# Pair products turned on VectorE, and one 512-column matmul for the high weights of t2 and t3

**Profile.** One profiled execution on the slowest core, in us unless ns is written; L12 is line 12 of the kernel. 1 busy time (PEld: TensorE's weight loads), 2 busy tenths in 40 slices (PEclk: granted clock), 3 DMA queues, 4 the chain that ended last, 5 costly groups with the idle time before them and its releaser, 6 DMA issues.

```text
span 615.0 us, 18176 instructions
## 1 busy us (share of the span) xinstructions
PE 564.8 (92%) x8145; PEld 538.5 (88%) x8145; DVE 214.7 (35%) x493; ACT 239.6 (39%) x507; POOL 396.9 (65%) x421
## 2 busy tenths in 40 slices
PE   0997269989999899999999999999999999999997
PEld 0675269978899899999999999999999999999997
DVE  6764535632341333232333134133413232213111
ACT  1773524543432343243434243244424342424232
POOL 5777777777777777777777777777777777200000
PEclk9999669999999999999999999999999999999999
DMA  6655647995349343754367434933394437400420
GB/s 128 159 115 120 166 80 228 339 341 125 53 71 309 58 54 55 249 134 56 52 161 223 54 54 75 307 55 53 54 283 98 56 53 205 146 3 1 173 102 2
DMA packets 35604, 77.66 MB, mean 126 GB/s; under 512 B 8140, under 2 KB 24028, under 8 KB 30740
## 3 DMA queue, kind: packets, MB, share of 16 engines
q0 software_dynamic: 13312, 27.29, 27.3%
q1 hardware_dynamic: 21496, 49.01, 23.1%
q10 hardware_dynamic: 720, 0.21, 0.2%
HBM read 68.08 MB, written 8.40 MB: 124 GB/s over the span
## 4 chain that ended last, share of the span: by engine, by line
PE 44%; POOL 40%; issue 13%; DMA 1%; ACT 1%; DVE 1%; DVEq 0%
POOL gathered L510 40%; PE acc L743 36%; PE unit L799 3%; PE bank L782 3%; DMA gathered<-table,row_of 1%; PE bank L757 1%; PE unit L813 1%; ACT feats L679 1%; ACT h L650 0%; DVE feats L518 0%; ACT acc L651 0%; DVE feats L517 0%; ACT h L647 0%; DVE h L572 0%; DVE prods L525 0%
## 5 line engine op out<-in xcount | busy, mean ns | idle before, releaser
L510 POOL DMA_INDIRECT gathered<-table,row_of x416 | 396.2, 952 | 129.7 <-issue 126.5
L743 PE MATMUL acc<-h,wt 128*128 128x256 f32 (+1 forms) x2232 | 299.0, 290 | 2.1 <-DVE h L572 1.7
L743 PEld LDWEIGHTS acc<-h,wt 128*128 128x128 f32 x2232 | 277.9, 191 | 8.5 <-DVE h L572 2.5
L650 ACT ACTIVATE h<-acc,bias 128x256 fp32r<-128x256 f32 (+1 forms) x104 | 51.0, 490 | 236.9 <-PE acc L743 236.9
L572 DVE TENSOR_TENSOR h<-acc,h 128x256 fp32r<-128x256 f32 (+1 forms) x104 | 46.2, 445 | 272.5 <-ACT acc L651 257.9
L743 PE MATMUL acc<-x,wt 126*128 126x256 f32 (+2 forms) x768 | 99.0, 287 | 1.4 <-DVE x L557 1.3
L743 PEld LDWEIGHTS acc<-x,wt 126*128 126x128 f32 (+2 forms) x768 | 95.0, 194 | 2.2 <-DVE x L557 1.7
L782 PE MATMUL bank<-eye,gathered 128*128 128x128 f32 x416 | 53.4, 278 | 15.5 <-ACT feats L679 12.4
L782 PEld LDWEIGHTS bank<-eye,gathered 128*128 128x128 f32 x416 | 46.4, 142 | 19.3 <-issue 15.2
L799 PEld LDWEIGHTS unit<-feats 128*27 128x27 f32 x4096 | 43.8, 106 | 19.5 <-issue 8.2
L799 PE MATMUL unit<-feats 128*27 128x26 f32 x4096 | 52.0, 194 | 9.4 <-issue 7.0
(11 more groups left out here) (49 smaller groups left out, 193.4 us busy)
## 6 DMA issues: line engine op xcount, KB each, us to landing
wt<-split_t SPq DMA_DIRECT2D x21, 1024.0 KB, 6.7
raw<-w_t SPq DMA_DIRECT2D x17, 512.0 KB
split_t<-wt SPq DMA_DIRECT2D x8, 1024.0 KB, 10.4
wt_fourth<-split_t SPq DMA_DIRECT2D x8, 1024.0 KB, 6.0
gathered<-table,row_of POOLq DMA_INDIRECT x416, 3.4
raw<-w_d SPq DMA_DIRECT2D x1, 512.0 KB
feats<-xT SPq DMA_DIRECT2D x4, 104.0 KB
rows<-idx SPq DMA_DIRECT2D x1, 208.0 KB, 2.7
```

The source lines that it names most:

```text
L510: nc.gpsimd.indirect_dma_start(gathered[:, t % SLOTS, c, :], None, table, bass.IndirectOffsetOnAxis(row_of[:, t, c:c + 1], 0)).then_inc(ga ...
L650: nc.scalar.activation(parts[0], source, ACT.Relu, bias=b)
L743: mm = nc.tensor.matmul(result, strip[0:height, a, k, :], given[0:height, b, k, :], start=(n == 0 and (a, b) == (0, 0)), stop=(n == len(bl ...
```

**Timings so far.**

- time, median of 3 runs: 616.38 us (615.44 to 616.72)
- profiled execution, span: 615.0 us
- TensorE matmul busy: 564.8 us (92%)
- GpSimd busy: 396.9 us (65%), the rest of its time up to 526 us is issue
- ScalarE, VectorE busy: 239.6 us (39%), 214.7 us (35%)
- chain that ended last, by engine: PE 44%, POOL 40%, issue 13%
- idle of the flips before: 15.5 us, 12.4 of it for ScalarE's copy of flipped rows
- eviction, ScalarE's first step (h) and VectorE's (h): 490 ns and 445 ns in the mean
- gathers: first starts at 4.57 us; 3.4 us from issue to landing

**Computes.**

```python
fm = emb_table[jnp.arange(26)[None, :], cat_idx]      # 2048 x 26 x 128
h = relu(dense_x @ Wd1 + bd1)                         # 13 -> 512
h = relu(h @ Wd2 + bd2)                               # 512 -> 256
dense = relu(h @ Wdf + bdf)                           # 256 -> 128
Z = concatenate([fm, dense[:, None, :]], axis=1)      # 2048 x 27 x 128
S = einsum('bie,bje->bij', Z, Z)
interactions = S[:, iu, ju]                           # the 351 pairs i < j
x = concatenate([interactions, dense], axis=-1)       # 479
x = relu(x @ Wt1 + bt1)                               # -> 1024
x = relu(x @ Wt2 + bt2)                               # -> 1024
x = relu(x @ Wt3 + bt3)                               # -> 512
x = relu(x @ Wt4 + bt4)                               # -> 256
return sigmoid(x @ Wo + bo)
```

**Change tried.** The pair products of a tile are no longer copied out and regrouped by TensorE: VectorE turns them with 32x32 transposes straight from PSUM into rows (14 instructions a tile, each step waiting for the one before), and each tile has its own stack of 3 transposes. In t2 and t3 the two matmuls with the high weights become one of 512 columns, over the high and the low input side by side, into a whole accumulator bank; its two halves are added on eviction, by a ScalarE copy to `cross` with the bias and a VectorE add back into PSUM, ahead of the two steps that make the high and the low half. The steps of the second tile of the next part come at later strips. The indices' layout and the order of the rows of t1's weights follow. The diff, cut to its core:

```diff
+SHORT, LONG = [2] + list(range(3, 15)), [1] + list(range(15, FEATS))
+ONE = 0
+SHORT_AT, LONG_AT = 1, P
+PLACE = {m: at + sum(group[:n]) for group, at in ((SHORT, SHORT_AT), (LONG, LONG_AT)) for n, m in enumerate(group)}
+SHORT_END, LONG_END = SHORT_AT + sum(SHORT), LONG_AT + sum(LONG)
+COLUMNS = LONG_END + J
+
+X_COLUMNS = [slice(LONG_AT, LONG_AT + P), slice(LONG_AT + P, LONG_END), slice(ONE, SHORT_END)]
+X_HEIGHTS = [c.stop - c.start for c in X_COLUMNS] + [E]
...
-def regroups(part):
-    return [("regroup", part, 0), ("regroup", part, 1)]
-
-
-def stacks(part):
-    return [[("dense", part), ("stack", part, 0)], [("stack", part, 1)]]
+def stacks(part, k):
+    return [("dense", part)] * (k == 0) + [("stack", part, k)]
...
-    steps += features(part, 0) + piece("t3") + features(part, 1) + regroups(part) + sum(stacks(part), [])
+    steps += features(part, 0) + stacks(part, 0) + piece("t3") + features(part, 1) + stacks(part, 1)
...
-NEXT_AT = [(6, 8, 9, 10, 11, 12, 14, 14, 15, 16, 17, 18, 19, 19, 20, 21) for _ in PARTS]
-
-NEXT_AT[0] = (9, 10, 12, 13, 14, 15, 16, 16, 17, 18, 18, 19, 20, 20, 21, 22)
+def next_at(number):
+
+    first = (6, 8, 9, 10, 11, 12, 13) if number else (9, 10, 12, 13, 14, 15, 16)
+    at = (16, 15, 16, 17, 18, 18, 19)[number]
+    return first + (at, at, at + 1, at + 2, at + 3, at + 4, at + 6)
+
+
+NEXT_AT = [next_at(number) for number in range(len(PARTS) - 1)]
...
-    steps = [[s] for s in features(following, 0) + features(following, 1) + regroups(following)] + stacks(following)
+    steps = [one for k in range(2) for one in [[s] for s in features(following, k)] + [stacks(following, k)]]
...
+def merged(step):
+
+    return step[0] == "strip" and step[2] in ("t2", "t3")
...
-        stacks_in = [unit[:, b].rearrange("p (h w) -> p h w", h=2) for b in range(2)]
+        stack_in = unit[:, 0, 0:3 * P].rearrange("p (k w) -> p k w", k=3)
...
-        products = [unit[:, u, 0:UNIT * CATS].rearrange("p (g i) -> p i g", i=CATS) for u in range(2)]
+        products = unit[:, :, 0:UNIT * CATS].rearrange("p u (v m) -> p m u v", m=CATS)
...
-                    for height, k, given in stacked(step):
-                        final_low = nc.vector.tensor_tensor(x[height, 1, k, :], given,
-                                                            x[height, 0, k, :].bitcast(F32), ALU.subtract)
-                    final_low.then_inc(low_y, 1)
+                    cols = tile_columns(step)
+                    nc.vector.tensor_tensor(x[:, 1, 0:3, cols], stack_in, x[:, 0, 0:3, cols].bitcast(F32),
+                                            ALU.subtract).then_inc(low_y, 1)
...
+                    if merged(step):
+                        main = result_at(step, now["acc"])
+                        dve.wait_ge(cross_read, now["merged"] + 1)
+                        nc.vector.tensor_tensor(main, main, cross[:], ALU.add).then_inc(acc_summed, 1)
...
-                    if with_bias(step):
+                    if with_bias(step) or merged(step):
...
-                            for to, given in bank_copies(kind, n, number % BANKS):
-                                final_copy = nc.vector.tensor_copy(to, given)
-                            final_copy.then_inc(even_bank_read, 1)
+                            nc.vector.tensor_copy(*bank_copy(n, number % BANKS)).then_inc(even_bank_read, 1)
...
-                if kind == "pair" and step[3:] == (0, 1):
+                if kind == "pair" and step[3:] == (1, 1):
+                    tile = now["unit"] // 2
                     dve.wait_ge(unit_done, now["unit"] + 1)
-                    nc.vector.tensor_copy(unit_target(step[2], 0), products[0]).then_inc(even_unit_read, 1)
+                    if tile:
+                        dve.wait_ge(stack_done, tile)
+                    else:
+                        dve.wait_ge(rows_set, 1)
+                    for n, (few, many) in enumerate(zip(SHORT, LONG)):
+                        if n:
+
+                            dve.wait_ge(rows_step, (len(SHORT) - 1) * tile + n)
+                        if n == 0:
+                            for m in (few, many):
+                                final_turn = nc.vector.transpose(rows[:, PLACE[m]:PLACE[m] + J], products[:, m - 1])
+                        else:
+                            step_out = PLACE[many] - PLACE[few]
+                            to = bass.AP(rows[:].tensor, PLACE[few], [[COLUMNS, P], [step_out, 2], [1, J]])
+                            final_turn = nc.vector.transpose(to, products[:, few - 1:many:many - few])
+                        if n < len(SHORT) - 1:
+                            final_turn.then_inc(rows_step, 1)
+                    final_turn.then_inc(rows_made, 1)
...
                     act.wait_ge(stack_done, now["stack"] + 1)
-                    for height, k, given in stacked(step):
-                        final_high = nc.scalar.activation(x[height, 0, k, :], given, ACT.Copy)
-                    final_high.then_inc(stack_high, 1)
+                    nc.scalar.activation(x[:, 0, 0:3, tile_columns(step)], stack_in, ACT.Copy).then_inc(stack_high, 1)
...
                     source = result_at(step, number)[0:height]
                     b = bias[:, column:column + 1]
-                    if with_bias(step):
+                    if merged(step):
+
+                        nc.scalar.activation(cross[:], acc[:, number % ACCS, 1, :], ACT.Identity, bias=b
+                                             ).then_inc(cross_read, 1)
+                        act.wait_ge(acc_summed, now["merged"] + 1)
+                    if with_bias(step) or merged(step):
...
-                if kind == "pair" and step[3:] == (1, 1):
-                    act.wait_ge(unit_done, now["unit"] + 1)
-                    nc.scalar.activation(unit_target(step[2], 1), products[1], ACT.Copy).then_inc(odd_unit_read, 1)
...
+                        last = n == len(blocks) - 1
+                        if merged(step):
+
+                            nc.tensor.matmul(acc[:, now["acc"] % ACCS], strip[:, 0, k, :], given[:, :, k, :],
+                                             start=(n == 0), stop=False)
+                            mm = nc.tensor.matmul(result, strip[:, 1, k, :], given[:, 0, k, :], start=False, stop=last)
+                            continue
...
-                    if kind == "regroup":
-
-                        pe.wait_ge(even_unit_read, upto(now["unit"], odd=False))
-                        pe.wait_ge(odd_unit_read, upto(now["unit"], odd=True))
...
-                            pe.wait_ge((even_unit_read, odd_unit_read)[u], now["unit"] // 2)
-                        if now["stack"] and step[2] == 0:
-
-                            pe.wait_ge(low_y, stack_split(step[1], u))
+                            pe.wait_ge(rows_made, now["unit"] // 2)
+                            if u == 0:
+
+                                pe.wait_ge(low_y, stack_split(now["stack"] - 1))
                     for v in range(half * UNIT // 2, (half + 1) * UNIT // 2):
                         for s in range(S):
                             one = feats[:, u * UNIT + v, s, :]
                             mm = nc.tensor.matmul(unit[J * s:J * s + FEATS, u, v * CATS:(v + 1) * CATS],
-                                                  one, one[:, 0:CATS], start=True, stop=True)
+                                                  one, one[:, 1:FEATS], start=True, stop=True)
                     if half == 1:
                         mm.then_inc(unit_done, 1)
...
                 if kind == "stack":
-                    if step[2] == 0:
-                        pe.wait_ge(rows_set, 2)
-                        pe.wait_ge(even_bank_read, upto(now["bank"], odd=False))
-                        pe.wait_ge(odd_bank_read, upto(now["bank"], odd=True))
-                    groups = CHUNK // S
-                    cols = (slice(0, HEAD), slice(HEAD, COLUMNS))[step[2]]
-                    height = cols.stop - cols.start
-                    for s in range(S):
-
-                        mm = nc.tensor.transpose(stacks_in[step[2]][0:height, :, s * groups:(s + 1) * groups],
-                                                 rows[:, s, cols], eye[:])
+                    pe.wait_ge(rows_made, now["stack"] + 1)
+                    for k, cols in enumerate(X_COLUMNS):
+                        mm = nc.tensor.transpose(stack_in[0:X_HEIGHTS[k], k, :], rows[:, cols], eye[:])
                     mm.then_inc(stack_done, 1)
```

More of the change, by code:

```diff
@@ L28, with row_of_x @@
 SLOTS = 2
[L31 to L43, removed]
+SHORT, LONG = [2] + list(range(3, 15)), [1] + list(range(15, FEATS))
[6 more added lines that the diff above has]
+X_HEIGHTS = [c.stop - c.start for c in X_COLUMNS] + [E]
+def row_of_x(block, row):
     if block == 3:
         return PAIRS + row
-    if block == 2 and row == TAIL:
+    if row >= X_HEIGHTS[block]:
+        return PAIRS + E
+    at = X_COLUMNS[block].start + row
+    if at == ONE:
         return PAIRS + E + 1
```

(86 more changed lines are left out.)

**Outcome.** New time over old: 1.082, so slower.

The changed kernel takes 668.89 us (median of 4 runs, 661.66 to 672.01) against 615.91 us (615.09 to 616.72) for the kernel before: a ratio of 1.082, 95% interval 1.076 to 1.088. By the medians it is 53.0 us slower. The ratio leaves out the slowest run of the four (672.01 us, counted as slow), which is also the one profiled: its span is 670.1 us, against 615.0 before.

What follows compares the result with a forecast made beforehand. TensorE and GpSimd's gathers were taken to bound the kernel; new waits take back most of TensorE's 26 us. At the end, 6 us won and 4 us less work, against 3 us more exposed, leave 7 us: 609 us, range 599 to 623.

Steps and rivals of the forecast that it cites:

- TensorE and the gathers are nearly level: Steady parts: TensorE takes 65.6 us a part, GpSimd's 52 row gathers of a part 65.3 us, so both share the pace.
- only until the gathers bind again: Steady parts: TensorE's savings bring a part to 62.4 us, but count only down to the gathers' 65.3 us.
- The transposes take 2.5 to 4 us a tile: VectorE's 14 transposes a tile, in 13 chained steps, estimated from a small copy's 193 ns at 2.5 to 4 us.
- One to two microseconds of idle TensorE a tile: Before a tile's stack: only one t2 strip, 2.9 us, covers the transposes, so 1 to 2 us idle takes back most gain.
- The forecast's own worse case: Transposes cost 4 us or more a tile, stalls 5 us or more a part: part 68 us, kernel some 625; slower 0.26.
- where I had 3.2: TensorE's savings, together 26 us, expressed per part: 3.2 us, before the new waits.
- Fourteen microseconds from the regroups: TensorE loses the 104 regroup transposes, claimed to save 14.1 us.
- Ten microseconds from the 512-column matmuls: In t2 and t3 one 512-column matmul (227 ns) replaces two of 256 (120 ns each): 13 ns in 768 places, 10 us.

**Why the prediction was wrong.**

I forecast 609 us, faster with a chance of 0.66, in a range of 599 to 623 us. The kernel took 668.89 us, 53.0 us more than the 615.91 us before.

**The main cause.** The stack of a tile can't start until VectorE has made 14 chained transposes, 3.7 us from the first to the last, and the new strip numbers leave TensorE little or nothing to do meanwhile. TensorE is idle 37.7 us ahead of the 16 stacks (1.5 us before), and behind these waits t1 of the last five parts starts at half its clock. With nothing changed but the strip numbers, so that four strips (three in the first part) lie between the second tile's last pairs and its stack, and two between the first tile's, the kernel took 621.59 us: 47 of the 53 us are the place of the steps. With TensorE kept busy through the wait by matmuls whose result nobody reads it took 653.56 us: about 15 of those 47 are the clock, about 32 the waits.

**TensorE and the gathers are nearly level.** This was the start of the forecast, and right for the kernel before: 65.6 us a part on TensorE against 65.3 for GpSimd's gathers. In the changed kernel a part took 75.1 us on TensorE, and the gathers waited 25.9 us for buffers. The expectation that savings would count "only until the gathers bind again" never came into play.

**The transposes take 2.5 to 4 us a tile.** Right: 12 of 250 ns and 2 of 192 ns, with the hand-over between the chained steps, took 3.73 us (530.04 to 533.77).

**One to two microseconds of idle TensorE a tile, and nothing behind them.** This is the step that failed. It was worked out for the first tile, where one t2 strip lies between the last pairs and the stack, and there it held: 1.79 us in the part at 499 us. It was carried over to the second tile without counting its places. A part has 22 strips, numbered 0 to 21. With `at` at 18 or 19, as for the last three parts, the last pairs (`at + 4`) and the stack (`at + 6`) both fall behind the last strip, so nothing lies between them: the wait was 3.83 us, and another 0.74 us for x, since t1 comes next and needs it at once. In the first part nothing lies between them for either tile, and both waits were 4.07 us. The numbers were in the diff. Added up, 1 to 2 us for 16 tiles are 16 to 32 us, and 37.7 were measured, so the waits alone explain only a part of the miss; the rest is what the sum had at nothing (the clock, 15 us, and the wait for x, 5.0 us) or with the wrong sign (the 512-column matmuls, below). The forecast's own worse case, stalls of 5 us or more a part, comes nearest, but without the clock it ended at 625 us, and its chance of 0.26 was too little.

**The clock.** It was missing from the sum altogether. The profile page of the kernel before already showed the granted clock down to six tenths in the first part, behind waits of TensorE. In the changed kernel it stood at 0.50, the 1.2 GHz level, from 535 to 544 us, behind idle times of 3.83 and 0.74 us, and 60 matmuls of t1 took 9.7 us there instead of 7.3. The Trainium skill, "TensorE: Matmul & The Clock Gate", section "HAM oscillation — how this bites in real kernels", tells of a loop in which a wait for data comes back in every round and makes TensorE start each round at the low clock. This trace agrees for t1 of the last five parts in the profile, which start so behind waits of 1.59 to 3.84 us; t1 of the second part, behind 1.58 us, did not.

A late part adds up so: 1.8 us at the first stack, 3.8 at the second, 0.7 for x, 4.1 for the clock (75.1 us against 71.0 with the wait filled) make 10.4; the part became 9.5 us longer. By this sum about 1 us a part is all that the removed work gave back, where I had 3.2.

**Fourteen microseconds from the regroups.** Too much. 14.1 us is their busy time, in which they overlap. In the chain of the kernel before, the 13 regroups of a part take 1.42 us, so some 11 us in all eight parts:

```profile
486.13 1.42 PE bank L782 x13
```

**Ten microseconds from the 512-column matmuls.** Wrong in size and then in sign. I took 227 ns for one of 512 columns from a run of them in the dense layers. In t2 the pair of one 512 and one 256 takes 0.352 us, as these starts show (from the run with this matmul alone added to the kernel before), against 0.360 for three of 256: 8 ns a place and 6 us in all.

```profile
578.15 0.40 PE L761 MATMUL acc<-h,wt 128*128 128x512 f32 x1
578.38 0.28 PE L763 MATMUL acc<-h,wt 128*128 128x256 f32 x1
578.50 0.40 PE L761 MATMUL acc<-h,wt 128*128 128x512 f32 x1
```

With the 512-column matmul and its longer eviction alone put into the kernel before, it took 624.26 us, 8 us more than without: the eviction goes through VectorE twice and frees the accumulator later (waits of 1.4 us in the first part where VectorE also splits weights; they explain 3.7 of the 8 us, the rest is open). With t2 and t3 put back in the changed kernel it took 661.81 us, 7 us less.

**What stays open.** With the strip numbers alone changed the kernel is still 0.8% slower than before (0.6 to 1.1%). With t2 and t3 put back on top of that it was 618.86 us (0.1 to 0.9% slower), and instead with the first part's stack behind its weight pieces 617.65 us (0.2% faster to 0.5% slower). The last pair of runs can't be told apart, so how these last microseconds divide between the longer eviction and the start isn't settled. The traces, one execution each, point to the start. In all six with VectorE's transposes the first part's two stacks wait 7.9 to 8.1 us together, t1 begins at 92.7 to 96.0 us (89.1 before, 88.8 with the merged matmuls alone), and the granted clock from 90 to 105 us is 0.56 to 0.77 (0.89 and 1.00). Up to the flips of the second part's first tile the three with the new strip numbers take 110.4 to 114.7 us, against 106.5 before; from there to the end 501.8 to 505.0 us, against 508.5. So the change, given room, does win a few microseconds behind the start, and loses them at it; no run took that start away.

**What to carry to other kernels.**

When work moves from one engine to another in a woven schedule, write out, for every place in the list, what the first engine has left to do until the result is due; an average over places hides the one where nothing is left. A wait on TensorE may cost more than its length, since the work behind it can run at half the clock: look at the granted clock by stretch, and test it by filling the wait with matmuls whose result nobody reads. An operation that saves matmuls but passes an accumulator through an engine twice can be paid for when the accumulator is wanted again.

**What the runs showed of the hardware that was not expected.**

Waits of similar size did not always lower the clock: in the changed kernel idle times of 1.58 and 0.82 us ahead of the second part's t1 left 60 of its matmuls at 7.30 us, while 1.59 and 0.82 us two parts later went with 9.89 us for 60, as the chain shows (granted clock 1.00 from 170 to 175 us, 0.63 from 312 to 322 us):

```profile
172.95 7.30 PE acc L748 x60
...
313.70 9.89 PE acc L748 x60
```

The runs of the same program fit that: from 661.66 to 672.01 us, with mean granted clocks of 0.948 in the fastest and 0.926 in the slowest. What decides between the two was not tried.
